# Fused decoder layer: weight thirds loaded first, their means in the score banks, and first products placed between the centrings

## The edit

The load of the first third of the weights is issued first, then the constants, the second third, the turned input `xT`, the last third, and the plain input `xt` at the end. The chunk sums go to banks 0 and 1 and the means to banks 2 and 3, with semaphores of their own (`chunks_in`, `part_in`, `mean_in`, `centred`), no longer through the ring. TensorE runs only the sums and mean of the first third ahead; those of the second stand before `qa0`, those of the third before `qb0`. VectorE measures the rows of the plain input behind the three centrings, ahead of them before. The exponential for lambda on ScalarE comes behind the three copies, and TensorE's wait for the constants stands ahead of the first transposes.

```diff
@@ -98,8 +98,6 @@
     sums = [["gvar", "kx0", "kx1", "vx0"] * s3, ["route0", "route1"] * s4 + ["wo0", "wo1"] * s3, ["qa0", "qb0"] * s1,
             ["kv0"] * s1 + ["qx0", "qx1"] * s3, ["qa1"] * s1 + ["x0", "x1"] * s3, ["qb1"] * s1 + ["x2", "x3"] * s3,
             ["kv1"] * s1, ["vx1"] * s3, ["h0"] * s3, ["gmean"] * s2 + ["h1"] * s3]
-    if stages == (1,):
-        sums[0] = ["cp0", "cp1", "cm0", "cp2", "cm1", "cm2"]
     if last:
         sums[0], sums[1] = ["gvar", "kx0", "kx1"], ["wo0", "wo1", "vx0", "route0", "route1"]
     for s in range(UNITS + 2):
@@ -237,6 +235,7 @@
     lam_exp = sem("lam_exp")
     x_in, xT_in, ctx_in, x1_load = sem("x_in"), sem("xT_in"), sem("ctx_in"), sem("x1_load")
     averager = sem("averager")
+    chunks_in, part_in, mean_in, centred = sem("chunks_in"), sem("part_in"), sem("mean_in"), sem("centred")
     full = {n: sem(f"bank{n}_full") for n in range(4, 8)}
     free = {n: sem(f"bank{n}_free") for n in range(4, 8)}
 
@@ -301,14 +300,17 @@
         def rows_of(a, i):
             return a[bass.ds(i * T, T), :].rearrange("(t p) d -> p t d", p=P)
 
-        sp.dma_start(xt[:, :, :], rows_of(x, 0)).then_inc(x_in, 16)
+        def projection(n):
+            s = slice(n * BANK, (n + 1) * BANK)
+            sp.dma_start(wqkv_sb[:, :, s], wqkv[:, :, s]).then_inc(wqkv_in[n], 16)
+
+        projection(0)
         sp.dma_start(tab[:, :], tabs).then_inc(consts_in, 16)
         sp.dma_start(col[:, :], cols).then_inc(consts_in, 16)
-        for n in range(3):
-            s = slice(n * BANK, (n + 1) * BANK)
-            sp.dma_start(wqkv_sb[:, :, s], wqkv[:, :, s]).then_inc(wqkv_in[n], 16)
-            if n == 0:
-                sp.dma_start(xT[:, :, :], xturn[0]).then_inc(xT_in, 16)
+        projection(1)
+        sp.dma_start(xT[:, :, :], xturn[0]).then_inc(xT_in, 16)
+        projection(2)
+        sp.dma_start(xt[:, :, :], rows_of(x, 0)).then_inc(x_in, 16)
         for dst, src in ((wo_sb[:, :, :], wo), (wx_sb[:, :, :, :], wx), (wr_sb[:, :, :], wr)):
             sp.dma_start(dst, src).then_inc(later_in, 16)
         sp.dma_start(ct[:, :, :], rows_of(ctx, 0)).then_inc(ctx_in, 16)
@@ -469,9 +471,6 @@
 
     @block.scalar
     def _(act):
-        act.wait_ge(made, 3)
-        nc.scalar.activation(lam[:, :], dots[:, :], ACT.Exp).then_inc(lam_exp, 1)
-
         def body(r, rd, part="ab", more=True):
             turns, sums = rd.at(r)
             s1, s2, s3, s4 = (n in rd.stages for n in (1, 2, 3, 4))
@@ -559,8 +558,10 @@
             if "a" in part:
                 if rd.key == -1:
                     for n in range(3):
-                        ps, freed = filled(act, sums, f"cp{n}")
-                        nc.scalar.copy(part_sum[:, n % 2, :], ps).then_inc(freed, 1)
+                        act.wait_ge(chunks_in, n + 1)
+                        nc.scalar.copy(part_sum[:, n % 2, :], psum[:, n % 2, :]).then_inc(part_in, 1)
+                    act.wait_ge(made, 3)
+                    nc.scalar.activation(lam[:, :], dots[:, :], ACT.Exp).then_inc(lam_exp, 1)
                 unit(0, gap0)
                 if s3:
                     context_key(1)
@@ -817,14 +818,13 @@
                 for t in range(TT):
                     measure(0, t, xt[:, t, :], b)
 
-            def centre_weights():
-
-                for n in range(3):
-                    ps, freed = filled(dve, sums, f"cm{n}")
-                    for c in range(KC):
-                        w = wqkv_sb[:, c, n * BANK:(n + 1) * BANK]
-                        ins = vec.tensor_tensor(w, w, ps, ALU.subtract)
-                    ins.then_inc(freed, 1)
+            def centre_weights(n):
+
+                dve.wait_ge(mean_in, n + 1)
+                for c in range(KC):
+                    w = wqkv_sb[:, c, n * BANK:(n + 1) * BANK]
+                    ins = vec.tensor_tensor(w, w, psum[:, 2 + n % 2, :], ALU.subtract)
+                ins.then_inc(centred, 1)
 
             def first_half():
 
@@ -841,8 +841,10 @@
                 if s2:
                     lowest(1, 0)
                 if rd.key == -1:
+                    centre_weights(0)
+                    centre_weights(1)
+                    centre_weights(2)
                     measure_rows(r + 1)
-                    centre_weights()
                 if s2:
                     reciprocals(0)
                 if s3:
@@ -954,9 +956,6 @@
     def _(pe):
         for n in range(4, 8):
             pe.sem_inc(free[n], 1)
-        pe.wait_ge(consts_in, 16 * 2)
-        pe.wait_ge(made, 2)
-
         def mm(out_, lhsT, rhs, start, stop):
             return nc.tensor.matmul(out_, lhsT, rhs, start=start, stop=stop)
 
@@ -1021,7 +1020,10 @@
 
             def qkv(t, part):
                 if rd.first(1) and t == 0:
-                    emptied(pe, sums, f"cm{part}")
+                    if part < 2:
+                        chunk_sums(part + 1)
+                        means(part + 1)
+                    pe.wait_ge(centred, part + 1)
                 product(("qa", "qb", "kv")[part] + str(t),
                         [[(xT[:, c, t * P:(t + 1) * P], wqkv_sb[:, c, part * BANK:(part + 1) * BANK]) for c in range(KC)]])
 
@@ -1050,6 +1052,21 @@
                 mm(ps, qx[:, 1, q * P:(q + 1) * P], kx[:, 1, :], False, True).then_inc(done, 1)
 
             heads = tab[:, HEADS:HEADS + P]
+
+            def chunk_sums(n):
+                pe.wait_ge(wqkv_in[n], 16)
+                if n >= 2:
+                    pe.wait_ge(part_in, n - 1)
+                for c in range(KC):
+                    ins = nc.tensor.matmul(psum[c * DH:(c + 1) * DH, n % 2, :], average[:, :], wqkv_sb[:, c, n * BANK:(n + 1) * BANK],
+                                           start=True, stop=True, skip_group_check=True)
+                ins.then_inc(chunks_in, 1)
+
+            def means(n):
+                pe.wait_ge(part_in, n + 1)
+                if n >= 2:
+                    pe.wait_ge(centred, n - 1)
+                mm(psum[:, 2 + n % 2, :], spread[:, :], part_sum[:, n % 2, :], True, True).then_inc(mean_in, 1)
 
             def visit(s):
                 if s2:
@@ -1072,26 +1089,8 @@
             visit(0)
             if rd.key == -1:
                 pe.wait_ge(averager, 2)
-                alone(pe)
-
-                def chunk_sums(n):
-                    pe.wait_ge(wqkv_in[n], 16)
-                    ps, done = begin(pe, sums, f"cp{n}")
-                    for c in range(KC):
-                        ins = nc.tensor.matmul(ps[c * DH:(c + 1) * DH, :], average[:, :], wqkv_sb[:, c, n * BANK:(n + 1) * BANK],
-                                               start=True, stop=True, skip_group_check=True)
-                    ins.then_inc(done, 1)
-
-                def means(n):
-                    emptied(pe, sums, f"cp{n}")
-                    product(f"cm{n}", [[(spread[:, :], part_sum[:, n % 2, :])]])
-
                 chunk_sums(0)
-                chunk_sums(1)
                 means(0)
-                chunk_sums(2)
-                means(1)
-                means(2)
             if s3:
                 pe.wait_ge(gdev_in, r)
                 product("gvar", [[(heads, gdev[:, :])]], UNITS)
@@ -1197,6 +1196,9 @@
             collect(6)
             if s1:
 
+                if rd.key == -1:
+                    pe.wait_ge(consts_in, 16 * 2)
+                    pe.wait_ge(made, 2)
                 pe.wait_ge(rope_sum, (r + 2) * (3 * TT))
                 turn("kT", [qk[:, t, (UNITS + g) * P:(UNITS + g + 1) * P] for g in range(2) for t in range(TT)])
                 turn_queries(0)
```

## The computation

```python
x = x + attn(layernorm(x), Wq, Wk, Wv, Wo, lambdas, gn_w, gn_b)
x = x + xattn(layernorm(x), ctx, QW, Qb, KW, Kb, VW, Vb)
x = x + moe(layernorm(x), router_w, w1, v1, w2)

def layernorm(x):                       # over the 512 features of a token
    m, v = mean(x), var(x)
    return (x - m) / sqrt(v + 1e-5)
# inside attn
q, k, v = h @ Wq, h @ Wk, h @ Wv        # h = layernorm(x)
```

## The kernel as it stood

| what | value |
|---|---|
| time of three runs, median | 1826.75 us |
| time of the profiled execution | 1829.51 us |
| its span in the trace | 1826.7 us |
| TensorE matmul busy | 1697.4 us, 93% of the span |
| VectorE, ScalarE, GpSimd busy | 1318.6, 824.4, 703.5 us |
| all transfers from 2.2 us to 22 us of the span | 337 to 519 GB/s |
| ScalarE, one copy of chunk sums to `part` | 0.58 us |
| VectorE, the first `rope(0)`, three operations | from 27.08 to 28.61 us |
| first transposes of q and k behind the products | from 46.03 us |

### One profiled run, no edit

One profiled execution on the slowest core, in us unless ns is written; L12 is line 12 of the kernel. 1 busy time (PEld: TensorE's weight loads), 2 busy tenths in 40 slices (PEclk: granted clock), 3 DMA queues, 4 the chain that ended last, 5 costly groups with the idle time before them and its releaser, 6 DMA issues. The chain is left out here.

```text
span 1826.7 us, 30796 instructions
## 1 busy us (share of the span) xinstructions
PE 1697.4 (93%) x9312; PEld 871.8 (48%) x9312; DVE 1318.6 (72%) x3685; ACT 824.4 (45%) x2949; POOL 703.5 (39%) x905
## 2 busy tenths in 40 slices
PE   6789999999999999999999999999999878489996
PEld 2354545454555555555555555555555444233332
DVE  3476778778787878787878788787878774565553
ACT  0454545454545454545454546364645451123221
POOL 2344444444444444343434343444444330124432
PEclk9789999999999999999999999999999989689998
DMA  5000101010101001010101010101010405299996
GB/s 206 22 24 12 47 26 47 24 46 24 46 24 36 35 34 36 34 36 24 47 23 47 23 47 23 47 23 47 23 36 12 192 12 230 99 352 371 376 369 186
DMA packets 47524, 153.87 MB, mean 84 GB/s; under 512 B 3888, under 2 KB 4144, under 8 KB 47216
## 3 DMA queue, kind: packets, MB, share of 16 engines
q1 hardware_dynamic: 40304, 135.41, 19.6%
q0 software_dynamic: 7168, 17.83, 4.2%
HBM read 126.47 MB, written 26.76 MB: 84 GB/s over the span
## 5 line engine op out<-in xcount | busy, mean ns | idle before, releaser
L427 POOL TENSOR_SCALAR ex<-ex,rden 128x128 f32<-128x128 f32 (+1 forms) x512 | 403.9, 805 | 510.1 <-DVE cmul L710 510.1
L485 ACT ACTIVATE ex<-psum,low 128x128 f32<-128x128 f32 (+1 forms) x1024 | 416.5, 421 | 390.6 <-DVE low L701 390.5
L961 PE MATMUL psum<-wqkv_sb,xT 128*128 128x512 f32 x768 | 351.2, 601 | 1.8 <-DVE wqkv_sb L826 1.8
L701 DVE TENSOR_REDUCE low<-psum 128x2 f32<-128x256 f32 (+1 forms) x512 | 259.5, 549 | 54.5 <-PE psum L994 54.5
L961 PE MATMUL psum<-wo_sb,oT 128*128 128x512 f32 x512 | 227.8, 599 | 9.0 <-ACT pexp L525 5.1
L719 DVE SCALAR_TENSOR_TENSOR diff<-ex,cmul 128x128 f32<-128x128 f32 (+1 forms) x512 | 191.2, 435 | 40.1 <-POOL ex L427 40.0
L961 PEld LDWEIGHTS psum<-wqkv_sb,xT 128*128 128x128 f32 x768 | 138.8, 190 | 153.5 <-issue 153.5
L485 ACT ACTIVATION_READ_ACCUMULATOR ex<-psum,low 128x1 f32 x1024 | 210.6, 206 | 0.0
L406 POOL TENSOR_SCALAR ve<-mv 128x1 f32<-128x1 f32 x96 | 21.9, 228 | 375.8 <-DVE mv L660 375.5
L493 ACT COPY diffT<-psum 128x384 f32<-128x384 f32 x256 | 111.2, 494 | 101.3 <-PE psum L971 100.4
L961 PEld LDWEIGHTS psum<-wo_sb,oT 128*128 128x128 f32 x512 | 95.5, 191 | 120.4 <-issue 115.3
(11 more groups left out here) (173 smaller groups left out, 2380.1 us busy)
## 6 DMA issues: line engine op xcount, KB each, us to landing
w_slot<-wexp SPq DMA_DIRECT2D x32, 1536.0 KB, 17.2
w_slot<-wexp SPq DMA_DIRECT2D x32, 768.0 KB, 18.7
table<-row SPq DMA_DIRECT2D x16, 576.0 KB, 2.9
xt<-x SPq DMA_DIRECT2D x16, 512.0 KB, 3.4
xT<-xturn SPq DMA_DIRECT2D x16, 512.0 KB, 3.4
ct<-ctx SPq DMA_DIRECT2D x16, 512.0 KB, 3.3
x<-x SPq DMA_DIRECT2D x16, 512.0 KB, 3.5
out<-x SPq DMA_DIRECT2D x16, 512.0 KB, 2.8
```

The costliest lines, as they stand in the source:

```text
L427: ins = nc.gpsimd.tensor_scalar(ex[:, j % 2, 2 * h, s], ex[:, j % 2, 2 * h, s], rden[:, j % 2, k:k + 1], None, ALU.mult)
L485: ins = nc.scalar.activation(ex[:, j % 2, q, s], psum[:, q, s], ACT.Exp, bias=low[:, j % 2, k:k + 1], scale=-1.0, accum_out=den[:, j % 2, ...
L701: ins = vec.tensor_reduce(low[:, j % 2, at:at + 2], psum[:, 2 * h:2 * h + 2, t * P:P + 2 * t * P], AX.X, ALU.min)
L961: return nc.tensor.matmul(out_, lhsT, rhs, start=start, stop=stop)
```

## A guess before measuring

With TensorE busy 93% of the span and the loop unchanged, only the opening counted: seven microseconds of earlier start, less the new stall, leave 0.5 to 3 us. About 1 us was expected, giving 1825.6 us, range 1822.8 to 1828.0.

## Measured

Change in run time: -0.18%.

| | before | after |
|---|---|---|
| median of 19 runs each, us | 1826.57 (1823.12 to 1828.09) | 1822.89 (1820.29 to 1827.79) |
| ratio, 95% interval | | 0.9982 (0.9975 to 0.9988), or 2.2 to 4.6 us less |
| profiled execution, us | 1829.51 | 1824.67 |
| its span, us | 1826.7 | 1822.9 |
| six first products end at | 44.04 us | 45.26 us |

The table is of one trace of each kernel, and it says where the time did not come from: the changed opening ends 1.2 us later than before, and still the kernel is faster. Here are lines of the page after: the span, the granted clock in 40 slices, and the group of the products of x and weights; the last line is that group in the page before.

A forecast was written before the change was run, and what follows sets the result against it.

The forecast's parts named there:

- a fast pace of TensorE from the second chunk sums on: Opening: strongest way to clearly faster, about 1823 us; faster by over 0.2% was given a chance of 0.12.
- the slow pace: TensorE in the opening: slow up to 16.7 us, fast only after almost 4 us of work; first product given one extra microsecond.
- The early loads: Opening: 1 MB no longer ahead of the first third brings first chunk sums from 8.81 to about 6.0 us, first mean to 10.8.
- The chain to the last centring: Opening: first product from near 16.1 to 20.5 us, last third's sums, copy and mean to 23.5, its centring to near 26.0.
- The new stall: Opening: late measuring puts first rotary step near 28.2 us, its bank free near 29.8; TensorE stands almost 3 us before third product.
- The four products behind the stall: End of the opening: four products from 29.8 us, at 3.43 us each, end at 43.5 us.
- The change is worth what it takes off the end of the six first products: Whole kernel: loop and experts unchanged, so only the first products' end, 44.04 us before, counts; about 1 us expected.

## Looking back

### Why the prediction was right in its range and wrong in its reason

The forecast was 1825.6 us, 1 us faster, in a range of 1822.8 to 1828.0 us. Measured are 1822.89 us against 1826.57 us, 3.7 us faster (2.2 to 4.6 by the interval of the ratio). It is inside the range, at its very edge, and by luck: what the forecast added up is the opening, and the gain that the runs can place lies in the loop. The number is also near the 1823 us that were forecast for a fast pace of TensorE from the second chunk sums on, but these took 1.93 us in the trace, at the slow pace, and the first products ended later than before.

**Main cause.** Of the 3.7 us the runs place 1.7 us, and these lie in the looped rounds, which the change doesn't touch; none are shown to come from the opening. Taking sums and means out of the ring of PSUM banks changed constants in VectorE's waits, and with them the place of an instruction in its stream. In the kernel before, one place of that stream cost 0.12 us in each of 12 looped rounds (0.36 us in the first), just ahead of an aggregate for which TensorE waits; in the kernel after, that place falls on a copy that waits for TensorE anyway. The loop shrank from 1205.30 to 1203.61 us, 1.69 us, and the place accounts for it: 0.12 us in 12 rounds and 0.24 us more in the first make 1.68 us. With one instruction that does nothing added to VectorE's opening, the kernel before lost this cost without any of the change, and gained as much as the change had brought (loop 1203.59 us, median 1823.12 us against 1826.91, ratio 0.998, 0.997 to 0.999), and the kernel after got it back (loop 1205.41 us, median 1825.15 us, ratio 0.9992, 0.9979 to 1.0005). Three more instructions in TensorE's stream changed nothing in the loop (1203.58 us). Eight traces fall in two groups: 1205.15 to 1205.41 us where the place is exposed, 1203.45 to 1203.65 us where it is hidden.

What the place is, the runs don't show. The Trainium skill, "Runtime: NRT & Kernel Launch", section "Instruction fetch mechanics", says that an engine's instruction memory is refilled in blocks of 256 instructions in sequence, at a cost that is mostly hidden. The traces agree with a fixed place in the stream and with hiding behind a wait; that the place is a block's edge is argued, not shown.

**The early loads: right.** The first sums were forecast for 6.0 us and the end of the first mean for 10.8 us; they came at 6.45 and 11.16 us (8.81 us for the sums before).

**The chain to the last centring: right.** The first product was to start near 16.1 us and end near 20.5 us, partly at the slow pace of TensorE, and the last centring to end near 26.0 us. They came at 16.14, 20.34 and 25.69 us. How much of the first product runs slowly is not set by the program: it took 4.20 us in one trace of the kernel after and 5.76 us in another, from the same start, and 3.60 us, from 15.18 us on, in the kernel that had three waits added on TensorE.

**The new stall: right.** Measuring the input behind the centrings was to hold the first rotary step until 28.2 us and the third product until 29.8 us, a stall of almost 3 us. They came at 27.91 and 29.59 us, with 2.99 us of stall. With the measuring put between the second and third centring the stall was 0.98 us and the products ended at 39.76 us; the median of that kernel, 1821.36 us over 10 runs, is not told apart from that of the kernel after.

**The four products behind the stall: mis-sized.** They were counted at 3.43 us each, to an end at 43.5 us; by the trace of before it is 3.47 us (20.84 us for six), and four of them took 13.97 us where the clock stayed up, 0.2 us more than was counted. Here they took 15.67 us and ended at 45.26 us, since the granted clock fell to 0.50 behind the stall. The forecast had the slow pace only at the start. The Trainium skill, "TensorE: Matmul & The Clock Gate", section "Part 1: The HAM clock gate", says that recent idleness lowers the clock, by a monitor that runs free of the kernel's start; the traces agree, as the same stall was followed by 15.67, 15.45 and 16.89 us for these products in three traces and by 13.97 us, with a granted clock of 1.00, in a fourth. So the opening, forecast as worth 0.5 to 1 us, ends 1.2 us later than before in the first pair of traces. Over four traces with this order, and the input measured last, the products end at 44.15 to 46.58 us, over three with the order before at 43.66 to 44.04 us.

**"The change is worth what it takes off the end of the six first products": wrong.** This is the step that failed. It held that everything behind is unchanged. It was unchanged in what it computes and in its text, but not in VectorE's instruction stream: the products ended 1.2 us later, and the loop behind them got 1.7 us shorter.

**What stays open.** The loop accounts for 1.7 of the 3.7 us. The rest is neither shown to come from the opening nor from elsewhere: with the costly place hidden in both, the two openings have medians of 1822.89 and 1823.12 us; with it exposed in both, 1825.15 and 1826.91 us. These medians are of separate sets of runs, and single runs of one kernel lie 5 us and more apart. Why the one instruction took 3.8 us from the median of before, and not 1.7, is open too. In the first pair of traces 2.9 us are saved behind the loop, where TensorE's clock goes up and down (granted 0.53 from 1454 to 1461 us and 0.97 in the next 3 us); but the second trace of the same kernel after took 404.3 us there, longer than before. So that saving isn't the change's.

### What to carry to other kernels

Code that a diff doesn't touch can still move: where a change alters constants or the number of instructions ahead of a loop, compare the length of a looped round before and after, at a hundredth of a microsecond, before crediting the place that was edited. When it differs, look for the one instruction whose idle time changed, and test it with one instruction that does nothing, in both kernels. And a load or measurement moved out of the way is only free if its first reader still waits for something else: here the factors of the input rows became the last thing that a bank waited for.

### What the runs showed of the hardware that was not expected

- A fixed place of VectorE's stream costs 0.12 us each time that the loop passes it, and 0.36 us the first time (0.87 against 0.51 us from copy to aggregate), when nothing hides it. In the straight-line copies of the same code, ahead of the loop and behind it, it doesn't appear (0.51 us at 211.94 and at 1417.22 us of the kernel before).
- Looped rounds repeat to 0.2 us in 1204 from one load of the program to the next, while the parts ahead of and behind the loop, with TensorE's clock at either level, vary by 1 to 5 us in the same kernel (after: the first store at 218.33 and 222.84 us, the rest 401.0 and 404.3 us; before: 217.47 and 215.60 us, 403.9 and 403.1 us). Nearly all that separates two traces of one kernel is there.
